# Attention on 32-row and 32-column tiles of TensorE, two groups ahead of the FFN

## What was changed

Scores become fp32 products of 32 rows (a pair of heads), four pairs on four row strips of the array, each into a PSUM bank of its own. The keys are then one tile of fp32 (two sides of a pair), and the query is one fp32 tile without a low part. Weighted values turn round: the values are the stationary operand of 32 columns, the probabilities stream through, and the result comes out transposed; the row sums come from a product with a tile `counted`, spread over the same rows. The transposes of the attention output fall away. The softmax has four buffers, and the layernorm's scaling moves from VectorE to ScalarE with a bias that GpSimd prepares. The loop body now interleaves FFN `e` with the end of the attention of group `e + 1` (output projection, residual, second layernorm) and the scores, softmax and values of group `e + 2`; the queries of group `e + 3` come at its end.

```diff
-                    for side in range(2):
-                        heads = slice(side * HG // 2, (side + 1) * HG // 2)
-                        o = bank[c][:, side * TOK // 2:(side + 1) * TOK // 2]
-                        q = qT[:, c * 2 + side, t * P:(t + 1) * P]
-                        mm(o, q, keys_hi[:, t, c, heads, :].rearrange("p h k -> p (h k)"), start=True, stop=False)
-                        last = mm(o, q, keys_lo[:, t, c, heads, :].rearrange("p h k -> p (h k)"), start=False, stop=True)
-                    last.then_inc(s_ps_ready, 1)
+                    for jj in range(JJ):
+                        rows = slice(jj * 2 * HD, (jj + 1) * 2 * HD)
+                        last = mm(banks[jj // 2][:, jj % 2, c * P:(c + 1) * P], qT[rows, c, t * P:(t + 1) * P],
+                                  keys[rows, t, c, :, :].rearrange("p a k -> p (a k)"), start=True, stop=True)
+                last.then_inc(s_ps_ready, 1)
...
-                for j in range(PAIRS):
-                    last = mm(attn_ps[t % 2][:, j * PW:j * PW + PVN], probT[:, t % 2, j, :], vals[:, t, j * PW:j * PW + PVN],
-                              start=True, stop=True)
+                bank = attn_ps[t % 2]
+                for c in range(C):
+                    for weights, at in ((None, 0), (counted[:, :], D)):
+                        for j in range(QUADS):
+                            pair = c * QUADS + j
+                            lhs = vals[:, t, pair, :] if weights is None else weights
+                            last = mm(bank[j * PW:(j + 1) * PW, at + c * P:at + (c + 1) * P], lhs, probT[:, t % 2, place(pair), :],
+                                      start=True, stop=True)
                 last.then_inc(pv_ready, 1)
-            def o_transposed(g):
-                transposes(trans_ps, attn, o_ready, g * B, oT_ps_ready)
...
-            def iteration(e, g, more):
-                for f in range(3):
+            def iteration(e, a, g, n, core, more):
+                hidden(e, 0)
+                hidden(e, 1)
+                if core:
+                    scores(g, 0)
+                for f in range(2, 5):
                     hidden(e, f)
...
+                if core:
+                    scores(g, 2)
+                    ffn_out(e, 0, 0, FC)
+                    scores(g, 3)
+                    ffn_out(e, 1, 0, FC)
+                    prob_transposed(g, 0)
+                    out_projection(a)
+                    prob_transposed(g, 1)
+                    weighted_values(g, 0)
+                    ffn_out(e, 2, 0, 2)
+                    prob_transposed(g, 2)
+                    weighted_values(g, 1)
+                    ffn_out(e, 2, 2, 4)
+                    if more:
+                        pe.wait_ge(x1_ready, a * C + C)
+                        x_transposed(n)
+                    prob_transposed(g, 3)
+                    weighted_values(g, 2)
+                    if more:
+                        queries(n)
+                    ffn_out(e, 2, 4, FC)
+                    weighted_values(g, 3)
+                    pe.wait_ge(pT_ready, g * (B * C) + B * C)
+                    f_transposed(a)
+                    ffn_out(e, 3, 0, FC)
+                else:
+                    out_projection(a)
+                    for t in range(B - 1):
+                        ffn_out(e, t, 0, FC)
+                    f_transposed(a)
+                    ffn_out(e, B - 1, 0, FC)
+            with pe.Fori(0, E - 3) as i:
+                iteration(i, i + 1, i + 2, i + 3, True, True)
+            iteration(E - 3, E - 2, E - 1, E, True, False)
+            iteration(E - 2, E - 1, E, E, False, False)
...
+            def scaled(g, n):
+                xg = group(g)
+                norm = (norm_x, norm_f)[n]
+                for t in range(B):
+                    if t % 2 == 0:
+                        act.wait_ge((bias1_ready, bias2_ready)[n], g * 2 + t // 2 + 1)
+                    activation(norm[:, t, :], xg[:, t, :], ACT.Identity, scale=rstd[:, n, t:t + 1],
+                               bias=bias_ln[:, n, t:t + 1]).then_inc((xn_ready, x1n_ready)[n], 1)
```

More of the change, by code:

```diff
@@ L134, in build @@
         ident2 = sb("ident2", [K, 2, K])
[L136 to L139, removed]
+        score_two = stack.enter_context(nc.psum_tensor("score_ps", [P, 2, TOK], F32))
+        trans_two = stack.enter_context(nc.psum_tensor("trans_ps", [P, 2, TOK], F32))
+        hid_two = stack.enter_context(nc.psum_tensor("hid_ps", [P, 2, TOK], F32))
+        attn_two = stack.enter_context(nc.psum_tensor("attn_ps", [P, 2, TOK], F32))
+        score_ps, trans_ps, hid_ps, attn_ps = ([two[:, i, :] for i in range(2)] for two in (score_two, trans_two, hid_two, attn_two))
+        score_banks, spare_banks, side_banks = (score_two, trans_two), (hid_two, attn_two), (score_two, hid_two)
         y_ps = [bank[:, 0:D] for bank in hid_ps] * 2
@@ L168, in group, with keys_part, place @@
             return xs[:, bass.ds(g * (B * D), B * D)].rearrange("p (b d) -> p b d", b=B)
[L170 to L182, removed]
+        def keys_part(side):
+            return (keys[:, :, :, side, :], kT.rearrange("p c b k -> p b c k"), parity[:, side:side + 1])
+        def place(pair):
+            return pair % JJ * C + pair // JJ
         def alone(engine):
@@ L282, in power @@
                                      ALU.pow).then_inc((rstd1_ready, rstd2_ready)[n], 1)
+                for half in range(2):
+                    tiles = slice(half * 2, half * 2 + 2)
+                    pool.wait_ge((rstd1_ready, rstd2_ready)[n], g * 2 + half + 1)
+                    gp.tensor_tensor(mean_rstd[:, n, tiles], stat2[:, n, tiles, 0], rstd[:, n, tiles],
+                                     ALU.mult).then_inc((product1_ready, product2_ready)[n], 1)
+                for half in range(2):
+                    tiles = slice(half * 2, half * 2 + 2)
+                    pool.wait_ge((product1_ready, product2_ready)[n], g * 2 + half + 1)
+                    gp.tensor_tensor(bias_ln[:, n, tiles], zeros[:, tiles], mean_rstd[:, n, tiles],
+                                     ALU.subtract).then_inc((bias1_ready, bias2_ready)[n], 1)
             def add_bo(g):
@@ L351, in _ @@
             split_set(wq_hi, wq_lo, 1, (wq_loaded, 32), sem("wq_hi_ready"), wq_ready)
[L352 to L364, removed]
+            pool.wait_ge(kT_ready, 1)
+            gp.tensor_scalar(*keys_part(1), 0.0, ALU.mult, ALU.add).then_inc(keys_ready, 1)
+            power(1, 0)
             split_set(wo_hi, wo_lo, 3, (wo_loaded, 16), sem("wo_hi_ready"), wo_ready)
@@ L369, in _, with iteration @@
             split_w1(0)
-            power(1, 0)
             pool.wait_ge(bo_ready, 1)
             add_bo(0)
+            add_bo(1)
             power(0, 1)
-            add_bo(1)
             add_b2(0)
-            def iteration(e, g, more):
+            power(2, 0)
+            add_bo(2)
+            def iteration(e, a, n, core, more):
                 split_w2(e)
+                if not core:
+                    power(a, 1)
+                pool.wait_ge(h_ps_ready, e * FC + FC)
+                split_w1(a)
                 if more:
[L380 to L383, removed]
+                    power(n, 0)
+                if core:
+                    power(a, 1)
                 if more:
[L385 to L390, removed]
+                    add_bo(n)
+                add_b2(a)
+            with pool.Fori(0, E - 3) as i:
+                iteration(i, i + 1, i + 3, True, True)
+            iteration(E - 3, E - 2, E, True, False)
+            iteration(E - 2, E - 1, E, False, False)
             split_w2(E - 1)
@@ L457, in transposes, with x_transposed, queries @@
                             last.then_inc(signal, 1)
[L459 to L466, removed]
+            def x_transposed(g, banks=score_ps):
+                transposes(banks, norm_x, xn_ready, g * B, xT_ps_ready)
+            def queries(g):
+                pe.wait_ge(xT_ready, g * C + C)
+                for m in range(C):
@@ L492, in prob_transposed @@
+            def prob_transposed(g, t, steady=True):
                 pe.wait_ge(p_ready, g * B + t + 1)
+                if t == 0 and steady:
+                    pe.wait_ge(shifted, g * (B * C) + B * C)
                 for c in range(C):
@@ L519, in out_projection @@
                     for c in range(C):
-                        if t == 0:
-                            pe.wait_ge(oT_hi_ready, g * C + c + 1)
-                        last = passes(score_ps[t // 2][:, t % 2 * D:(t % 2 + 1) * D], oT_hi[:, c, tile], oT_lo[:, c, tile],
-                                      wo_hi[:, c, :], wo_lo[:, c, :], c == 0, c == C - 1,
-                                      w_lo_ready=(oT_ready, g * C + c + 1) if t == 0 else None)
+                        if t % 2 == 0 and c == 0:
+                            pe.wait_ge(oT_ready, g * 2 + t // 2 + 1)
```

(260 more changed lines are left out.)

290 lines of the change are left out of this document (105 added, 185 removed).

## What the kernel has to compute

```python
n = layernorm(x)
q, k, v = split_heads(n @ Wq + bq), split_heads(ctx @ Wk + bk), split_heads(ctx @ Wv + bv)
s = einsum('bhqd,bhkd->bhqk', q, k) / sqrt(16)
w = softmax(where(mask == 0, -1e9, s))
x = x + tanh(g_x) * (merge_heads(einsum('bhqk,bhkd->bhqd', w, v)) @ Wo + bo)
h = gelu(einsum('becd,efd->becf', layernorm(x) by expert, w1) + b1)
x = x + tanh(g_f) * (einsum('becf,edf->becd', h, w2) + b2)
```

## The kernel as it stood

| | |
|---|---|
| median of 3 runs | 408.03 us (407.17 to 410.51) |
| profiled execution: span | 409.2 us (no separate time of its own is given) |
| TensorE matmuls, busy | 390.9 us, 96% |
| TensorE weight loads, busy | 355.6 us, 87% |
| VectorE, busy | 314.4 us, 77% |
| ScalarE, busy | 228.6 us, 56% |
| GpSimd, busy | 221.7 us, 54% |

### One profiled run, no edit

The page is one execution under the profiler, slowest core; times in us unless marked ns, Lnnn a source line. Parts: engine busy times, 40 slices in busy tenths (PEclk is TensorE's granted clock), DMA queues, the critical chain, the costliest instruction groups (busy, mean ns, idle before and its releaser), DMA issues.

```text
span 409.2 us, 7979 instructions
## 1 busy us (share of the span) xinstructions
PE 390.9 (96%) x2716; PEld 355.6 (87%) x2716; DVE 314.4 (77%) x632; ACT 228.6 (56%) x342; POOL 221.7 (54%) x273
## 2 busy tenths in 40 slices
PE   4989879999999999999999999999999999998997
PEld 4778758999889988999889988999889998898887
DVE  3999878597887789687986789687896789745461
ACT  1587266833876357833777346843767346841560
POOL 4679286055940869045950859035950859430740
PEclk9999979999999999999999999999999999999899
DMA  5940202102130021302130021302120021330101
GB/s 172 332 183 13 92 1 66 50 2 104 51 115 0 6 96 51 115 0 103 51 115 0 0 103 51 115 0 103 51 103 13 0 103 51 117 104 1 51 2 51
DMA packets 7742, 28.02 MB, mean 68 GB/s; under 512 B 1648, under 2 KB 3056, under 8 KB 5680
## 3 DMA queue, kind: packets, MB, share of 16 engines
q1 hardware_dynamic: 7728, 27.84, 18.9%
HBM read 23.65 MB, written 4.19 MB: 68 GB/s over the span
## 4 chain that ended last, share of the span: by engine, by line
issue 44%; POOL 26%; PE 19%; DVE 6%; POOLq 1%; DMA 1%; ACT 1%; SPq 1%; DVEq 0%
POOL w_lo L302 13%; POOL xs L290 4%; PE hid_ps L400 3%; PE hid_ps L405 3%; PE hid_ps L408 3%; PE attn_ps L507 3%; POOL rstd L281 3%; POOL xs L326 3%; POOL w_hi L298 3%; PE trans_ps L498 2%; PE score_ps L408 1%; DVE norm L841 1%; DMA xs<-in_x 1%; PE score_ps L400 1%; PE score_ps L405 1%
## 5 line engine op out<-in xcount | busy, mean ns | idle before, releaser
L281 POOL TENSOR_TENSOR rstd<-var_eps,minus_half 128x2 f32<-128x2 f32 x32 | 23.3, 745 | 154.3 <-DVE var_eps L832 154.2
L302 POOL TENSOR_TENSOR w_lo<-w_raw,w_hi 128x512 fp32r<-128x512 f32 x64 | 88.4, 1410 | 0.0
L906 DVE TENSOR_TENSOR hT_lo<-hid,hT_hi 128x512 fp32r<-128x512 f32 x64 | 61.1, 977 | 15.5 <-ACT hT_hi L729 15.3
L400 PE MATMUL hid_ps<-w_hi,hT_hi 128*128 128x256 f32 x240 | 71.3, 297 | 0.0
L408 PE MATMUL hid_ps<-w_hi,hT_lo 128*128 128x256 f32 x240 | 68.4, 285 | 0.0
L405 PE MATMUL hid_ps<-w_lo,hT_hi 128*128 128x256 f32 x240 | 68.3, 285 | 0.0
L721 ACT ACTIVATE hid<-hid_ps,b_sb 128x512 f32<-128x512 f32 x64 | 44.1, 689 | 34.4 <-DVE hT_lo L906 18.3
L507 PE MATMUL attn_ps<-vals,probT 128*128 128x96 f32 x512 | 60.4, 274 | 0.0
L507 PEld LDWEIGHTS attn_ps<-vals,probT 128*128 128x128 f32 x512 | 59.1, 192 | 0.0
L400 PE MATMUL hid_ps<-fT_hi,w_hi 128*128 128x512 f32 x128 | 52.8, 413 | 0.9 <-ACT fT_hi L715 0.7
L704 ACT ACTIVATE probT<-trans_ps 128x512 f32<-128x512 f32 x64 | 34.8, 595 | 28.3 <-PE trans_ps L498 27.7
(11 more groups left out here) (128 smaller groups left out, 823.9 us busy)
## 6 DMA issues: line engine op xcount, KB each, us to landing
w_raw<-in_w SPq DMA_DIRECT2D x16, 1024.0 KB, 4.8
out<-xs SPq DMA_DIRECT2D x7, 512.0 KB, 2.6
xs<-in_x SPq DMA_DIRECT2D x1, 3072.0 KB, 15.3
xs<-in_x SPq DMA_DIRECT2D x2, 512.0 KB, 5.2
b_sb<-in_b SPq DMA_DIRECT2D x8, 128.0 KB, 4.7
out<-xs SPq DMA_DIRECT2D x1, 384.0 KB, 2.3
probT<-in_ctx SPq DMA_DIRECT2D x1, 256.0 KB, 3.8
prob<-in_wk SPq DMA_DIRECT2D x1, 256.0 KB, 4.4
```

Source lines behind the costliest of these rows:

```text
L302: last = gp.tensor_tensor(lo[:, part], w_raw[:, part], hi[:, part].bitcast(F32), ALU.subtract)
L400: mm(o, w_hi, m_hi, start=start, stop=False)
L906: v.tensor_tensor(hT_lo[:, f, :], hid[:, f % 2, :], hT_hi[:, f, :].bitcast(F32), ALU.subtract).then_inc(h_ready, 1)
```

## Timing with the edit

New time over old: 0.9953, so close to no change.

The changed kernel takes 406.64 us (median of 18 runs, 406.2 to 408.09) against 408.09 us before: a ratio of 0.9953, 95% interval 0.9935 to 0.9972. That is half a per cent faster, and 30 us more than the forecast of 377 us. Its profiled execution took 406.64 us with a span of 404.8 us.

What follows compares the result with a forecast made beforehand. The prediction took TensorE to bound the loop. It summed 408 - 17 (FFN-only iteration) + 12 (prologue) - 6 x 4 (shorter period) = 379 us and took 377 us, with 354 to 402 us for 8 times in 10.

Steps and rivals of the forecast that it cites:

- loop period of 42 us: In the loop: small tiles save 4 us a group of TensorE time, so the period becomes about 42 us instead of 46.
- The key splitting falls away (about -4 us), the second group adds some 16 us: +12 us: In the prologue, scores to first FFN matmul: no key splitting, about -4 us; a second attention group, some 16 us; +12 us.
- 2 us a token tile: In the loop's attention: instructions on different small tiles overlap, not fourfold; about 2 us a tile, 8 us a group.
- with waits on the longer chain through softmax, query and residual roughly as now: In the loop: waits on that longer chain stay roughly unchanged, with the period at about 42 us.
- the forecast's strongest way to be wrong: In the loop: small tiles don't overlap at all, the period grows by 9 us, the kernel takes about 457 us.
- The iteration without new attention: In the loop: one of seven full iterations becomes an FFN-only one of about 29 us, so -17 us.

## Afterwards

### Why the prediction was wrong

It forecast 377 us, from a loop period of 42 us instead of 46, one full iteration replaced by one that holds little but an FFN, and a prologue 12 us longer. The kernel took 406.64 us against 408.09.

**Main cause.** What the loop gained was paid at the ends of the program. From the first matmul of FFN 0 to that of FFN 7 the change saves 39.0 us; the first FFN matmul comes 27.4 us later (83.7 instead of 56.3 us), and the last FFN takes 7.2 us longer. That leaves 4.4 us in the profiled executions. With the new tiles but a distance of one group the first FFN matmul came at 62.2 us, and the whole kernel took 419.46 us, so 21.5 of the 27.4 us are the second group's attention, with the third group's queries, ahead of the loop.

**The step that failed: "The key splitting falls away (about -4 us), the second group adds some 16 us: +12 us".** Measured: the first scores came 2.3 us later, not earlier, and the stretch from there to the first FFN matmul grew by 25.1 us. The 16 us came from VectorE being busy 19.56 of 20 us in the prologue before: I took the stretch for VectorE's work and added the second group's work. That row covers 20 to 40 us only; from the first scores to the first FFN matmul VectorE was busy 28.3 of 32.2 us. After the change the stretch is a chain that alternates between the engines: of its 57.3 us 24.3 are TensorE's, 22.2 VectorE's, the rest ScalarE's, GpSimd's and gaps. With plain copies in place of VectorE's reciprocals of the row sums VectorE had 9.8 us less to do in this stretch, and it became 0.7 us shorter (some 2 us, an estimate, without a fall of the clock in that run alone).

So the second group cost 21.6 us instead of 16, and the other 3.5 of the 25.1 us are the first group's own part, which grew from 32.2 to 35.7 us by the run with one group ahead. In the loop the FFN fills most of such waits; ahead of it nothing does, and TensorE waited 17.5 instead of 5.6 us and ran at 1.2 GHz behind two of them. Which order of the engines would shorten it stays open: with two hidden products of the first FFN put into one of the waits the kernel took 408.24 us, since the first gelu began at 88.07 us, where it had begun at 88.08 without them.

**The missing term: the end.** The sum had nothing for the last FFN. The last FFN took 32.9 us, where it had taken 25.7. The iteration ahead of it, with an FFN and no new group's attention, lasts only 27.3 us. GpSimd has to split the last expert's first weight matrix in it, which stands behind the second layernorm's power in its program (GpSimd was idle for 7.0 us until VectorE's variance came), and then the second, which waits for its load into the only buffer for raw weights. TensorE waited 4.8 us for that second split, and ran the next 25 matmuls 0.21 us apart instead of 0.12, at a granted clock of 0.50, which is 1.2 GHz. With the last matrix loaded early into another buffer and its split shared with VectorE, the last FFN took 27.1 us and the kernel 400.76 us.

**The period: 44.0 us, not 42.** The small tiles cost 2 us a token tile as forecast, 8 us a group instead of 12. But scores of the third tile now wait 1.4 us an iteration for VectorE's shift (the subtraction of the maximum), and queries 0.3 us; before, the loop showed no such wait in a steady iteration. The step that failed here is "with waits on the longer chain through softmax, query and residual roughly as now": the period fell by 2.4 us, from 46.4, and not by 4. With plain copies for the reciprocals it was 43.1 us, so they hold 0.9 us of it, though the wait of 1.4 us stayed. Six iterations together brought 19.7 us, not 24, and that flatters the period: the last of them is 4 us shorter than the others because it has no queries to compute, a group's queries having moved ahead of the loop, and the first one before the change had been 2.5 us longer than the others, at a lower clock.

**What was right.** Tiles overlap, so the forecast's strongest way to be wrong, tiles that run one after the other and a period 9 us longer, didn't come. The iteration without new attention saved 19.3 us against a full one, where 17 were forecast.

**What I would have credited wrongly.** The loop's gain looks like the tiles'. With the same tiles one group ahead the period was 46.7 us against 46.4 before, in the one order tried: TensorE had less to do, 43.4 us an iteration instead of 46.2, and waited for the rest. With a distance of two groups the loop keeps 2.4 us. That no order one group ahead could keep it too is not shown.

### What to carry to other kernels

Work that a deeper pipeline took out of the loop here wasn't moved at its price in the loop: ahead of the loop it had nothing to hide behind, and there its chain of dependencies counted, not any one engine's busy time. So price the fill by elapsed time along that chain (here 32 us for a first group before the change and 21.6 us for a second behind it, against the 19.3 us that the dropped iteration saved), and price the drain by what the shortened last iterations still have to load and prepare.

### What the runs showed of the hardware

VectorE's reciprocal costs by the element: 252 ns for 128x16 and 1753 ns for 128x256, 6.3 ns for each further element of a row, where a copy of 128x256 took 425 ns. So spreading each row sum over 16 rows, which spared a transpose, made the reciprocal seven times as dear. The Trainium skill says in "VectorE: DVE Perf Modes", First, the fixed hardware budget, that the reciprocal is an iterative division with a repeat count of 8; a price per element well above a copy's fits an iteration, and no run shows the count.

Four strips of the array worked side by side for fp32 records of 128 columns, nearer to fourfold than I had expected: sixteen score records in 0.66 us, thirty-two value records in 1.01 us, against 1.70 us for sixteen full-width records of 96 columns.
